# Mixture-of-experts kernel with a recurrent layer: GpSimd's pause between row scatters made twice as wide

## The chip, the cores and the metric

One Trainium2 chip, one core in use. The time is device microseconds (us) of one execution, the median of the runs shown. Five engines run side by side and meet at semaphores: TensorE (PE; its weight loads are PEld), VectorE (DVE), ScalarE (ACT), GpSimd (POOL) and SyncE (SP), which here only issues transfers. DMA moves data between the on-chip buffer and device memory.

## The reference

4096 tokens (32 sequences x 128 steps) of width 128 pass two layers, each added to its input. Cut to what matters:

```python
# layer 0: a polynomial conditioning, then 8 experts, two of them per token
z = cond0(fside, cond, x)
gates, picked = top2(softmax((z @ Wg + bg) / 5))
x = x + sum(gates[e] * (gelu(z @ W1[e] + b1[e]) @ W2[e] + b2[e]) for e in picked)
# layer 1: a recurrent conditioning (128 steps, one after the other), then
# one shared expert and 8 experts, two of them per token
h[t] = tanh(x[t] @ Wx + b + h[t - 1] @ Wh)
w, picked = top2(softmax(layernorm(h) @ gate_w.T))
x = x + swiglu(h, shared) + sum(w[e] * swiglu(h, expert[e]) for e in picked)
```

## The kernel before

**Routing by scatter.** In either layer each token's row (128 values, its gate and its destination) is sent twice, once for each chosen expert, into a buffer in device memory that is sorted by expert (`regions`). POOL does this: one indirect DMA sends 128 rows, so a layer has 64 of these sends (line 515). SP loads them back in 71 tiles of 128 rows, called slots, each of one expert. PE, ACT and DVE compute a slot; DVE ends it with `gate_result` (lines 1035 to 1047), which writes the gated rows into `y_row`, a ring of 12 buffers. POOL sends each slot's rows with one more indirect DMA (line 547) into `results`, in token order. SP loads `results` into `parts` when enough sends have landed, and DVE adds them up (lines 1073 and 1078 in layer 0, 1197 and 1198 at the end).

**Stages.** Layer 0's routing over five groups of blocks; its 71 slots; the recurrent layer in 8 blocks of 16 steps (the stream), which starts on PE behind the last slot; the shared expert's 4 tiles and layer 1's 71 slots; the last additions and the stores. Layer 1's sends of the first six blocks (48) are spread over the stream and have no pause. The others are 8 ahead of the first result, and 8 that alternate with the results of slots 8 to 15.

**POOL's queue.** POOL does its instructions strictly in the order written. Ahead of each send outside the stream stands `rest()`: a memset of a buffer `pause` that nothing reads, and a wait of POOL for its own memset. There are 222: 64 + 71 in layer 0, and 16 + 71 in layer 1.

```python
            def rest():                                                   # lines 502 to 506
                rests[0] += 1
                pool.memset(pause[:, :], 0.0).then_inc(rested, 1)
                pool.wait_ge(rested, rests[0])
...
            for r in range(LAYER_SLOTS[0]):                               # lines 556 to 558
                rest()
                send_result(0, r)
```

**The ring.** `gate_result` of slot r waits until the send of slot r - 12 has landed, and PE's down projection of a slot waits until DVE has read the result two slots before. So DVE, and behind it PE, can be at most 12 slots ahead of what has landed. In layer 1 DVE adds block 0's parts right behind slot 61 (`SUM_AT`), and for that waits until the results of slots 0 to 54 have landed and SP has loaded them.

Of the kernel before, what the change touches and what calls it, by code (L numbers as in the profile page):

```python
# [138 lines left out]
FIRST_OUT = 2  # L139


PAUSE = 128


def b_use(n):
# [66 lines left out]
def build(nc, consts, x, fside_BxS_0, cond_1024, L0_cond_coeffs, L0_ffn_Wg, L0_ffn_bg, L0_ffn_W1, L0_ffn_b1,  # L212
# [5 lines left out]
    with ExitStack() as ctx:  # L218
        def sb(name, shape, dt=F32):
            return ctx.enter_context(nc.sbuf_tensor(name, shape, dt))  # L220
# [80 lines left out]
        picks = rt["pick0"], rt["pick1"]  # L301
        unused, pause = sb("unused", [P, 1]), sb("pause", [P, PAUSE])
        stats, moments = sb("stats", [P, NT, 6]), sb("moments", [P, NT, 2])
# [1346 lines left out]
```

## Time and profile before

| what | us |
|---|---|
| median of 3 runs | 482.11 |
| lowest and highest | 481.46, 489.64 |
| profiled execution | 482.11 |
| its span, first to last instruction | 480.3 |
| outside the span | 1.8 |

The profiled execution has the median's time. Busy time of an engine is not what bounds the kernel by itself: the chain of waits tells which engine's work was released last.

### The profile page before, as it was taken

To read this page: it belongs to the slowest core of one execution; us is meant where nothing else is said; L and a number is where in the kernel's file an instruction comes from. 1 tells how busy PE (TensorE), PEld (TensorE's weight loads), DVE (VectorE), ACT (ScalarE), POOL (GpSimd) and SP (SyncE) were. 2 spreads that over 40 slices of the span, in tenths; PEclk is the share of its full clock that TensorE was granted. 3 is DMA by queue.
4 is the path that set the end of the run, shared out by engine and by line. 5 is a ranking of instruction groups with operands and counts; after the bars stand their busy time and mean duration, and the time that the engine had idled before them with its cause. 6 is when DMAs were issued, how large, how long until landed. Compare 5 with 4: busy or idle time off the path is not lost.

```text
span 480.3 us, 10430 instructions
## 1 busy us (share of the span) xinstructions
PE 407.3 (85%) x2428; PEld 328.7 (68%) x2428; DVE 338.3 (70%) x1299; ACT 205.1 (43%) x660; POOL 330.8 (69%) x511
## 2 busy tenths in 40 slices
PE   3879885669999899769999999997978999999540
PEld 3465654647998787656778888874766888888430
DVE  4788688497887667564787777786878677767472
ACT  1221113405776566433555455443443555555110
POOL 0558788888878888788246666664666788788880
PEclk9898567578999999989999999997998999999775
DMA  5995111135543332451311111112322433331756
GB/s 150 286 329 159 45 49 42 50 89 118 142 104 97 91 95 72 139 171 38 106 60 35 47 39 40 41 40 74 90 73 61 126 107 91 92 90 47 261 167 191
DMA packets 48152, 49.80 MB, mean 104 GB/s; under 512 B 8627, under 2 KB 37246, under 8 KB 47966
## 3 DMA queue, kind: packets, MB, share of 16 engines
q1 hardware_dynamic: 38680, 30.46, 23.6%
q0 software_dynamic: 8640, 17.84, 11.1%
q10 hardware_dynamic: 774, 0.84, 0.6%
q8 instruction: 23, 0.38, 0.4%
q14 instruction: 35, 0.29, 0.2%
HBM read 27.99 MB, written 21.12 MB: 102 GB/s over the span
## 4 chain that ended last, share of the span: by engine, by line
PE 40%; POOL 26%; DVE 14%; issue 9%; DMA 7%; ACT 1%; SPq 1%; DVEq 1%; POOLq 0%; ACTq 0%
PE banks L1265 35%; POOL results L547 16%; POOL regions L515 5%; POOL pause L505 5%; DMA results<-y_row,y_dest 4%; PE banks L1269 4%; DMA parts<-results 2%; DVE stream L806 1%; PE banks L1354 1%; DMA base<-in_x 1%; DVE stream L804 1%; DVE stream L810 1%; DVE y_row L1047 1%; DVE stream L801 1%; DVE base L1197 1%
## 5 line engine op out<-in xcount | busy, mean ns | idle before, releaser
L547 POOL DMA_INDIRECT results<-y_row,y_dest x142 | 140.1, 987 | 44.8 <-POOL pause L505 35.2
L515 POOL DMA_INDIRECT regions<-first_w,pos x64 | 62.2, 972 | 47.0 <-ACT hT L649 28.7
L515 POOL DMA_INDIRECT regions<-parts,pos x64 | 63.3, 989 | 18.1 <-POOL pause L505 17.9
L649 ACT ACTIVATE hT<-banks,pcol 128x32 f32<-128x32 f32 x128 | 36.9, 288 | 57.3 <-PE banks L1265 56.7
L708 ACT ACTIVATE silu_row<-banks 128x256 f32<-128x256 f32 x75 | 28.8, 385 | 69.5 <-PE banks L1265 69.5
L631 ACT COPY act_col<-banks 128x256 f32<-128x256 f32 x146 | 54.1, 370 | 7.3 <-PE banks L1269 6.5
L1269 PE MATMUL banks<-const_sb,act_row 128*128 128x128 f32 x292 | 56.9, 277 | 0.0
L1265 PEld LDWEIGHTS banks<-hT,wh 128*128 128x128 f32 x256 | 39.5, 189 | 23.3 <-ACT hT L649 19.7
L1269 PEld LDWEIGHTS banks<-const_sb,act_row 128*128 128x128 f32 x292 | 41.8, 144 | 18.5 <-issue 2.0
L1265 PE MATMUL banks<-first_w,act_col 128*128 x284 | 45.4, 283 | 9.3 <-DVE y_row L1047 7.8
L505 POOL MEMSET pause<- 128x128 f32 x222 | 48.7, 220 | 5.6 <-issue 5.4
L1143 DVE TENSOR_TENSOR act_row<-silu_row,banks 128x256 f32<-128x256 f32 x75 | 31.4, 420 | 29.4 <-ACT silu_row L708 27.2
L1265 PE MATMUL banks<-hT,wh 128*128 128x32 f32 x256 | 50.4, 279 | 0.0
L1265 PE MATMUL banks<-first_w,state 128*128 x142 | 45.6, 404 | 1.5 <-issue 0.6
L1265 PEld LDWEIGHTS banks<-first_w,act_col 128*128 128x128 f32 x284 | 37.6, 193 | 12.4 <-issue 11.8
L1265 PE MATMUL banks<-wd,act_col 128*128 x284 | 45.0, 283 | 0.9 <-DVE y_row L1047 0.9
L625 ACT ACTIVATE act_row<-silu_row 128x256 f32<-128x256 f32 x71 | 29.6, 417 | 31.9 <-DVE silu_row L1033 29.0
L1265 PE MATMUL banks<-wgu_hi,state_hi 128*128 x71 | 35.8, 504 | 6.2 <-DVE act_row L1143 5.7
L1265 PEld LDWEIGHTS banks<-wd,act_col 128*128 128x128 f32 x284 | 38.7, 198 | 1.3 <-issue 1.1
L1265 PE MATMUL banks<-hT,sw_raw 128*128 128x256 f32 x112 | 38.0, 421 | 0.0
L1044 DVE TENSOR_TENSOR y_row<-banks,first_w 128x128 f32<-128x128 f32 x71 | 20.4, 288 | 23.9 <-DMA results<-y_row,y_dest 17.8
L1033 DVE TENSOR_TENSOR silu_row<-banks,first_w 128x256 f32<-128x256 f32 x71 | 29.6, 417 | 5.8 <-issue 3.1
(192 smaller groups left out, 868.6 us busy)
## 6 DMA issues: line engine op xcount, KB each, us to landing
parts<-results SPq DMA_DIRECT2D x16, 512.0 KB, 3.9
hT<-regions SPq DMA_DIRECT2D x71, 65.0 KB, 1.9
wgu<-regions SPq DMA_DIRECT2D x71, 65.0 KB, 1.8
results<-y_row,y_dest POOLq DMA_INDIRECT x142, 2.4
base<-in_x SPq DMA_DIRECT2D x12, 128.0 KB, 3.2
out<-base SPq DMA_DIRECT2D x20, 64.0 KB
regions<-const_sb SPq DMA_DIRECT2D x18, 65.0 KB
first_w<-in_L_ffn_W SPq DMA_DIRECT2D x1, 1024.0 KB, 8.0
```

Source lines behind the costliest of these rows:

```text
L505: pool.memset(pause[:, :], 0.0).then_inc(rested, 1)
L515: pool.indirect_dma_start(regions[layer], bass.IndirectOffsetOnAxis(ap=poss[layer][q][:, t, k:k + 1], axis=0), hrows[layer][:, q, t, k, :] ...
L547: pool.indirect_dma_start(results[layer], bass.IndirectOffsetOnAxis(ap=y_dest[:, s:s + 1], axis=0), y_row[:, s, :], None).then_inc(results ...
L625: nc.scalar.activation(act_row[:, j % ACT_RING, :], silu_row[:, j % SILU_RING, :], ACT.Gelu).then_inc(slot_act[0], 1)
L631: nc.scalar.copy(act_col[:, j % ACT_RING, :], act_turned_ps[:, j % 2, 0:HID]).then_inc(act_copied[layer], 1)
L649: nc.scalar.activation(hT[:, hcols(n, step_col(s), B)], rnn_ps[:, p, step_col(s):step_col(s) + B], ACT.Tanh, bias=pcol[:, ROW_CB:ROW_CB + ...
L708: nc.scalar.activation(silu_row[:, q % SILU_RING, :], up_ps[:, q % 2, 0:HID], ACT.Silu).then_inc(slot_silu, 1)
L1033: dve.tensor_tensor(silu_row[:, j % SILU_RING, :], up_ps[:, j % 2, 0:HID], b1[:, bass.ds(e * HID, HID)], ALU.add).then_inc(biased, 1)
L1044: link(dve.tensor_tensor(y, result, b2[:, bass.ds(e * D, D)], ALU.add))
L1143: dve.tensor_tensor(act_row[:, q % ACT_RING, :], silu_row[:, q % SILU_RING, :], up_ps[:, q % 2, HID:2 * HID], ALU.mult).then_inc(slot_act[ ...
L1265: return nc.tensor.matmul(dst, w, v, start=start, stop=stop, **kw)
L1269: ins = nc.tensor.transpose(bank[:, t * P:(t + 1) * P], tile, ident)
```

## The change

The buffer `pause` gets 256 columns in place of 128, so each of the 222 memsets writes 128 partitions x 256 values. It has no other effect on an instruction: the order on each engine, all waits and all transfers are as before. The buffer takes 512 bytes more of each partition.

```diff
-PAUSE = 128
+PAUSE = 256
```

## Rows read from the trace of the kernel before

**Rows 1.** The page: busy time of each engine, and the chain's shares by line.
```profile
PE 407.3 (85%) x2428; PEld 328.7 (68%) x2428; DVE 338.3 (70%) x1299; ACT 205.1 (43%) x660; POOL 330.8 (69%) x511
...
PE banks L1265 35%; POOL results L547 16%; POOL regions L515 5%; POOL pause L505 5%; DMA results<-y_row,y_dest 4%; PE banks L1269 4%; DMA parts<-results 2%; DVE stream L806 1%; PE banks L1354 1%; DMA base<-in_x 1%; DVE stream L804 1%; DVE stream L810 1%; DVE y_row L1047 1%; DVE stream L801 1%; DVE base L1197 1%
```

**Rows 2.** Timeline of POOL: start us, us, what; in brackets idle before and releaser.
```profile
27.65 0.20 POOL L505 MEMSET pause<- 128x128 f32 x1 [5.41 <-issue]
...
123.64 0.97 POOL L547 DMA_INDIRECT results<-y_row,y_dest  x1 [0.28 <-DVE y_row L1047]
124.61 0.27 POOL L505 MEMSET pause<- 128x128 f32 x1
125.15 0.96 POOL L547 DMA_INDIRECT results<-y_row,y_dest  x1 [0.28 <-POOL pause L505]
...
126.61 0.97 POOL L547 DMA_INDIRECT results<-y_row,y_dest  x1 [0.28 <-POOL pause L505]
```

**Rows 3.** POOL's groups from 28 to 211 us: count, busy us, mean ns, idle before.
```profile
L515 POOL DMA_INDIRECT regions<-parts,pos x64 | 63.3, 989 | 18.1 <-POOL pause L505 17.9 <-DVE y_row L1047 0.3
L547 POOL DMA_INDIRECT results<-y_row,y_dest x59 | 57.4, 973 | 17.3 <-POOL pause L505 13.6 <-DVE y_row L1047 3.7
L505 POOL MEMSET pause<- 128x128 f32 x123 | 27.1, 220 | 0.1
```

**Rows 4.** The waits: DVE's for landed results, in total, times, longest.
```profile
DVE y_row L1044 <- DMA results<-y_row,y_dest: 17.8, 18, 2.5
```

**Rows 5.** Timelines of POOL and DVE where layer 0's slots end.
```profile
206.99 0.96 POOL L547 DMA_INDIRECT results<-y_row,y_dest  x1 [0.28 <-DVE y_row L1047]
...
210.25 0.29 DVE L1044 TENSOR_TENSOR y_row<-banks,first_w 128x128 f32<-128x128 f32 x1 [2.55 <-DMA results<-y_row,y_dest]
...
212.05 0.29 DVE L1044 TENSOR_TENSOR y_row<-banks,first_w 128x128 f32<-128x128 f32 x1 [0.53 <-PE banks L1265]
...
231.65 1.42 POOL L541 TENSOR_TENSOR rstd<-var,const_sb 128x4 f32<-128x4 f32 x1 [2.04 <-DVE var L833]
```

**Rows 6.** The chain in order of time: start us, us, what.
```profile
211.18 11.71 PE banks L1265 x54
...
310.44 12.68 PE banks L1265 x78
...
443.59 2.24 DMA results<-y_row,y_dest
```

**Rows 7.** Timeline of POOL: the last result for which it waited.
```profile
361.37 0.97 POOL L547 DMA_INDIRECT results<-y_row,y_dest  x1 [2.83 <-DVE y_row L1047]
```

**Rows 8.** POOL's groups from 361 to 469 us.
```profile
L547 POOL DMA_INDIRECT results<-y_row,y_dest x64 | 63.2, 987 | 21.4 <-POOL pause L505 17.1 <-DVE y_row L1047 3.1 <-issue 1.2
L505 POOL MEMSET pause<- 128x128 f32 x71 | 15.6, 219 | 0.1
```

**Rows 9.** Timeline of DVE in layer 1's slots, and its wait for block 0's parts.
```profile
441.47 0.42 DVE L1143 TENSOR_TENSOR act_row<-silu_row,banks 128x256 f32<-128x256 f32 x1 [0.35 <-ACT silu_row L708]
...
442.95 0.42 DVE L1143 TENSOR_TENSOR act_row<-silu_row,banks 128x256 f32<-128x256 f32 x1 [0.36 <-ACT silu_row L708]
...
449.93 0.69 DVE L1197 TENSOR_TENSOR base<-base,parts 128x512 f32<-128x512 f32 x1 [5.88 <-DMA parts<-results]
```

**Rows 10.** POOL's memsets by group; then L505: min/median/max ns.
```profile
L488 POOL MEMSET prow<- 128x128 f32 x1 | 0.2, 205 | 0.3 <-POOLq L1641 0.3
...
L1641 POOL MEMSET const-float32-1.0<- 128x1 f32 x1 | 0.1, 105 | 0.0
L1641 POOL MEMSET const-float32-0.0<- 128x1 f32 x1 | 0.1, 99 | 0.2 <-issue 0.2
...
L505 POOL MEMSET pause<- x222: 194/219/290, 27.7 to 467.8; 128x128 f32 x111
```

**Rows 11.** Timeline of POOL in the stream: a send without a pause ahead.
```profile
258.57 0.95 POOL L515 DMA_INDIRECT regions<-first_w,pos  x1 [0.30 <-issue]
```

**Rows 12.** Timelines: long sends of POOL beside DVE's work at that time.
```profile
219.18 1.31 POOL L547 DMA_INDIRECT results<-y_row,y_dest  x1 [0.28 <-POOL pause L505]
...
215.96 4.90 DVE L1129 TENSOR_TENSOR wgu_lo<-wgu,wgu_hi 128x512 fp32r<-128x512 f32 x8
```

## The prediction

> **What bounds the kernel now.** I read the page first, then the chain of waits, then POOL's own timeline, since the change touches POOL alone. By busy time PE (85%) leads and POOL (69%) is third [rows 1]. That misleads. In the chain's shares by line the two lines of sends and the pause have 16 + 5 + 5 = 26% of the span, so a quarter of the end time is POOL's, in a kernel where POOL computes next to nothing [rows 1]. The chain also says where: it is on PE through the stream, from 211 to 323 us, and on POOL's sends in the two slot stages [rows 6].
>
> POOL's timeline shows why. From 27.65 us on it repeats one pattern: pause 0.22 us, 0.28 us idle, send 0.97 us, so a send every 1.46 us (125.15 to 126.61) [rows 2]. The groups say that this holds all the way from 28 to 211 us: 123 pauses of 220 ns, 64 + 59 sends with means of 989 and 973 ns, and idle time ahead of them of 18.1 + 17.3 = 35.4 us, which is 0.29 us for each [rows 3]. An idle time that is always the same is no wait for another engine, whatever releaser a row names (some name DVE's y_row at that same 0.28 us): POOL always has its next send ready and is saturated. The other side is DVE, which in layer 0 waited 18 times, 17.8 us in total, until a result had landed [rows 4]: the ring of 12 is full, and PE is held behind it. The second such stretch begins at 361.37 us, after the last true wait (2.83 us for DVE's y_row) [rows 7]: 64 results and 71 pauses until 469 us, again with about 0.3 us ahead of each send [rows 8].
>
> **The change, term 1: what one wider pause costs.** Each memset writes 128 more columns. Memsets of one column took 99 and 105 ns, one of 128 columns 205 ns [rows 10]: (205 - 102) / 127 = 0.81 ns a column, so 128 more columns cost 0.104 us. The pause itself has a median of 219 ns, as it mostly begins right behind a send [rows 10]. With all of that taken as slope, (219 - 102) / 127 x 128 = 0.118 us, my upper value in the forecast. The lower value takes the fixed part as 120 ns, somewhat more than either row of one column: (205 - 120) / 127 x 128 = 0.086 us. I take 0.104, because both ends of that slope are undisturbed memsets of the same type. I expect a pause of about 325 ns.
>
> The Trainium skill, in "GPSIMD Engine Reference", section "Elementwise — side-by-side cycle accounting", gives as GpSimd's best case about 1.8 cycles an element at 1.2 GHz. As an estimate by that page 128 columns more would cost 192 ns, and the time would be 482.1 + 192 x 0.192 = 519.0 us. The rows speak against it for a memset: at that price 128 columns alone are 192 of the 205 ns, which leaves 13 ns for what a memset of one column shows as 99 to 105.
>
> **Term 2: does a longer memset move the send?** Yes, and the trace has a case. The pause at 124.61 us took 0.27 us, 0.05 more than usual; the idle time behind it was again 0.28, and the send came 1.51 us after the one before (123.64 to 125.15) where the next came after 1.46 [rows 2]. The 0.28 us follow the memset's end and absorb nothing. Sends without a pause have 0.30 us ahead of them [rows 11], so the pace of 1.46 us is no floor of the sends either.
>
> **Term 3: how many pauses lie on the path, layer 0.** The stream starts on PE at 211.18 us behind slots whose results wait for the ring [rows 6]. DVE resumes at 210.25 us after 2.55 us of waiting for a landed result, and PE's last down projection then makes DVE wait for 0.53 us, before 212.05 [rows 5]. That is slot 67, then 69; slot 68, between them, needed the send of slot 56 to have landed, the one at 206.99 us [rows 5] (59 sends until 211 us, the last two are slots 57 and 58 [rows 3]). Ahead of slot 56's send are 64 + 57 = 121 pauses, all in the saturated stretch. 121 x 0.104 = **12.6 us** later is the stream.
>
> The 14 pauses behind slot 56 are hidden: they delay POOL by 14 x 0.104 = 1.5 us against the stream, and POOL's next work, rstd at 231.65 us, had waited 2.04 us for DVE [rows 5]. 2.04 less the 0.2 to 0.3 of any start is still more than 1.5. The stream itself has no pause and is a chain of PE and ACT, so it moves as a whole.
>
> **Term 4: layer 1.** The 8 scatters and 8 results ahead of 361.37 us have 16 pauses, together at most 1.7 us. They are hidden by the wait of 2.83 us ahead of slot 7's send [rows 7], which was for DVE, not for POOL. From then on 71 pauses are left [rows 8]. POOL's path is unbroken from there to the last send: the 64 results have 21.4 us of idle time ahead of them, 2.8 of it the wait at 361.37 and 1.2 an "issue", which leaves 0.28 us for each of the others [rows 7, 8]. 71 x 0.104 = **7.4 us**.
>
> I checked that DVE and PE follow here and aren't late by another reason. PE's slots come every 1.48 us (441.47 to 442.95) [rows 9], a hair slower than POOL's 1.46, so PE and POOL now run nearly in step, POOL some 7 slots behind (slot 54 is sent at 443.59 us [rows 6], when DVE is at slot 61). With a pause of 0.325 POOL's pace becomes 1.57, it falls behind by 0.1 us a slot, 4 to 5 us over the 46 slots from 8 to 54, three slots more, and touches the ring's limit. That costs nothing of its own, as DVE has to wait at slot 61 anyway for sends 0 to 54 and their load: 5.88 us before [rows 9], about 5.88 again or more after. The last slots need DVE from 449.93 us on [rows 9]; that moves by 55 x 0.104 = 5.7 us, while POOL's backlog moves by more, so POOL stays last.
>
> **The sum.** 121 + 71 = 192 of 222 pauses lie on the path: 192 x 0.104 = 20.0 us. The profiled execution took 482.11 us, of which 480.3 are its span, and is the median of the runs. I forecast 482.1 + 20.0 = **502.1 us**, 4.1% slower; with 0.086 us 498.6, with 0.118 us 504.8.
>
> **Rival 1: the memset's whole time scales with its columns.** Then the one column's 99 ns would be no fixed part, and a pause would take 0.22 us more: 192 x 0.22 = 42 us, 524 us. The 30 hidden pauses would come out too (14 x 0.22 = 3.1 is over the 2.04 us of slack), another 1 or 2 us. For it: the short memsets are back to back and their durations could be all latency. Against it: prow's 205 ns [rows 10]. The page's 519 us belongs here. Chance 0.07.
>
> **Rival 2: not slower, the pause is absorbed.** The mechanism: POOL's 0.28 us behind the memset is the end of something that runs since the send before, the pace is set by that, and the wider memset only eats into the idle time. Up to 0.28 us could be eaten, so the price is between 0 and the full 0.104; it decides where a pause costs less than 9.6 / 192 = 0.050 us. At nothing the time is 482 us. Against it is the one longer memset that moved its send by all of its length [rows 2]; for it, that this is one case of 0.05 us. Chance 0.06.
>
> **Rival 3: a wider spacing relieves the sends.** Some sends take 1.3 us, such as that at 219.18, during DVE's subtraction with two inputs in the buffer [rows 12]. If spacing cured all of them, the means of 989 and 973 [rows 3] and 987 [rows 8] would fall to the usual 970: 64 x 0.019 + 59 x 0.003 + 64 x 0.017 = 2.5 us, and the 1.2 us of "issue" at most: 482.1 + 20.0 - 3.7 = 498.4 us, still slower. With the lower slope it is 494.9. The Trainium skill, "SBUF — State Buffer", section "Who interferes with whom", has a DVE instruction with two inputs there contend with a GpSimd instruction that reads there, and not with one that only writes. The long sends agree with the first half (1.31 us beside L1129 [rows 12]). By that rule the cause is DVE's instruction and no crowding of sends, and a wider memset, which only writes, neither cures nor adds any. Chance 0.03.
>
> **How the numbers follow.** Forecast 0.82, rivals 0.07, 0.06 and 0.03; the last 0.02 is for what I haven't seen and stands for faster. The forecast's own 498.6 to 504.8, widened by rival 3 at the lower end and by 3 us at the upper for pauses that are hidden now and come out and for the runs' spread, makes 495 to 508; rivals 1 and 2 stay outside. About 2% is what a measurement of this kernel tells from no change. Slower by over 2% (491.8): 0.82 + 0.07 + 0.03 = 0.92. Within 2%: 0.06. Faster: 0.02.
>
> **What would show it.** Pauses of 0.32 to 0.33 us; sends 1.57 us apart with 0.28 us idle, from 28 us on; slot 0's send at 123.64 + 64 x 0.104 = 130.3 us; the stream's start on PE at about 223.8; the same length from there to the first slots; the last stretch of POOL longer by 7.4. I am wrong if the pause takes 0.4 us or more, if the idle time behind it shrinks, or if PE's clock falls in layer 0's slots, so that PE is late where POOL was.

## The result, and the profile after

| | before | after |
|---|---|---|
| median, us | 483.28 (4 runs) | 503.99 (4 runs) |
| lowest and highest, us | 481.46, 489.64 | 503.45, 506.09 |
| profiled execution, us | 482.11 | 502.87 |
| its span, us | 480.3 | 501.1 |

The ratio is 1.045, with a 95% interval of 1.0409 to 1.0492: slower by 4.5%. The forecast was 502.1 us with a range of 495 to 508. Ratios, here and below, compare fast executions alone, and of the four of before that leaves out the one of 489.64 us, whose time is over 1.5% above the fastest.

The page of the changed kernel has the same engines in the same order. POOL's busy time is up by 23.0 us from its 330.8 [rows 1], and its memsets, which took 219 ns in the median [rows 10], are now:

```profile
PE 416.6 (83%) x2428; PEld 330.4 (66%) x2428; DVE 341.2 (68%) x1299; ACT 207.3 (41%) x660; POOL 353.8 (71%) x511
...
L505 POOL MEMSET pause<- x222: 301/325/332, 29.2 to 488.7; 128x256 f32 x111
```

325 - 219 = 106 ns more for each. 222 x 0.106 = 23.5 us of POOL's work has become 20.8 us of span. The groups of POOL from 28 to 224 us answer to [rows 3] (count, busy us, mean ns, idle time ahead):

```profile
L515 POOL DMA_INDIRECT regions<-parts,pos x64 | 64.7, 1011 | 18.0 <-POOL pause L505 17.2 <-issue 0.6 <-DVE pos L948 0.3
L547 POOL DMA_INDIRECT results<-y_row,y_dest x58 | 56.0, 965 | 17.0 <-POOL pause L505 6.7 <-issue 6.1 <-DVE y_row L1047 4.2
L505 POOL MEMSET pause<- 128x256 f32 x122 | 39.7, 325 | 6.7 <-issue 6.5
```

The idle time ahead of the 122 sends is 35.0 us, 0.29 us each, as before. So the longer memset ate none of it. POOL's timeline where layer 0's slots end, and the first row of layer 1's last stretch, answer to [rows 5] and [rows 7]:

```profile
222.07 1.00 POOL L547 DMA_INDIRECT results<-y_row,y_dest  x1 [0.28 <-POOL pause L505]
...
246.00 1.04 POOL L541 TENSOR_TENSOR rstd<-var,const_sb 128x4 f32<-128x4 f32 x1
...
375.57 0.96 POOL L547 DMA_INDIRECT results<-y_row,y_dest  x1 [1.86 <-DVE y_row L1047]
```

The send of slot 56 is 15.1 us later than before. POOL still waits for DVE ahead of slot 7's send, 1.86 us in place of 2.83, so the 16 pauses ahead of it are still covered. rstd now starts with no wait at all, where it had waited 2.04 us: that cover is used up, and what came of it is told with the stream below. To see when the stream starts and ends I take ScalarE's first and last tanh, first of the kernel before:

```profile
215.06 0.29 ACT L649 ACTIVATE hT<-banks,pcol 128x32 f32<-128x32 f32 x1 [4.86 <-PE banks L1265]
...
321.80 0.29 ACT L649 ACTIVATE hT<-banks,pcol 128x32 f32<-128x32 f32 x1 [0.50 <-PE banks L1265]
```

and of the changed one:

```profile
228.03 0.29 ACT L649 ACTIVATE hT<-banks,pcol 128x32 f32<-128x32 f32 x1 [2.23 <-issue]
...
336.82 0.29 ACT L649 ACTIVATE hT<-banks,pcol 128x32 f32<-128x32 f32 x1 [0.50 <-PE banks L1265]
```

The span's 20.8 us thus split in three: 13.0 us up to the stream, 2.0 us in the stream (106.7 and 108.8 us long), 5.8 us behind it (158.5 and 164.3 us). The first and the third are the two terms of the sum. The second is taken up below. It is in part luck that 20.8 lies so near the forecast's 20.0: the stream's 2.0 us were not in the sum, and the third part is 1.6 us under its term of 7.4.

One page line is a warning. The chain's shares by engine were PE 40% and POOL 26% before; now they are:

```profile
PE 62%; POOL 12%; DVE 11%; issue 8%; DMA 4%; ACT 1%; SPq 1%; DVEq 0%; POOLq 0%; ACTq 0%
```

POOL's pace is the bound more than before, and its share of the chain has halved. In a second execution of the same kernel (after_again, below) it is 19%. The first one's trace has no landing time for any send of results, and landings are what leads the chain from DVE back to POOL; that this is the reason is not shown. The constant 0.28 us ahead of the sends and the longer memsets say who sets the pace; the chain's share doesn't.

### The profile page after: what moved, and what is told of

The parts are those of the page before. It is cut to its first block, busy times and chain, and to the rows that moved or that the text cites. A ratio compares the mean times of both kernels' runs of the same rounds, so it can differ in the third digit from the quotient of the medians.

```text
span 501.1 us, 10430 instructions
## 1 busy us (share of the span) xinstructions
PE 416.6 (83%) x2428; PEld 330.4 (66%) x2428; DVE 341.2 (68%) x1299; ACT 207.3 (41%) x660; POOL 353.8 (71%) x511
## 4 chain that ended last, share of the span: by engine, by line
PE 62%; POOL 12%; DVE 11%; issue 8%; DMA 4%; ACT 1%; SPq 1%; DVEq 0%; POOLq 0%; ACTq 0%
PE banks L1265 52%; PE banks L1269 7%; POOL regions L515 7%; PE banks L1354 3%; POOL pause L505 3%; POOL results L547 2%; DMA results<-y_row,y_dest 1%; DMA parts<-results 1%; DVE y_row L1047 1%; DMA base<-in_x 1%; DMA regions<-parts,pos 0%; ACT wgu_hi L612 0%; DMA wgu<-regions 0%; DVE base L1197 0%; DVE state_lo L1136 0%
## 5 line engine op out<-in xcount | busy, mean ns | idle before, releaser
L547 POOL DMA_INDIRECT results<-y_row,y_dest x142 | 138.5, 975 | 43.1 <-POOL pause L505 20.9
L515 POOL DMA_INDIRECT regions<-parts,pos x64 | 64.7, 1011 | 18.0 <-POOL pause L505 17.2
L505 POOL MEMSET pause<- 128x256 f32 x222 | 72.2, 325 | 6.8 <-issue 6.5
L1265 PE MATMUL banks<-first_w,act_col 128*128 x284 | 46.5, 286 | 9.0 <-issue 4.3
L1143 DVE TENSOR_TENSOR act_row<-silu_row,banks 128x256 f32<-128x256 f32 x75 | 31.4, 419 | 26.1 <-issue 13.6
L1265 PE MATMUL banks<-first_w,state 128*128 x142 | 46.9, 414 | 2.7 <-issue 1.2
```

Of the source, the lines that this page charges most:

```text
L515: pool.indirect_dma_start(regions[layer], bass.IndirectOffsetOnAxis(ap=poss[layer][q][:, t, k:k + 1], axis=0), hrows[layer][:, q, t, k, :] ...
L547: pool.indirect_dma_start(results[layer], bass.IndirectOffsetOnAxis(ap=y_dest[:, s:s + 1], axis=0), y_row[:, s, :], None).then_inc(results ...
L1143: dve.tensor_tensor(act_row[:, q % ACT_RING, :], silu_row[:, q % SILU_RING, :], up_ps[:, q % 2, HID:2 * HID], ALU.mult).then_inc(slot_act[ ...
L1265: return nc.tensor.matmul(dst, w, v, start=start, stop=stop, **kw)
```

## The experiments

Ten more kernels were run, the changed one again among them. Each comparison is with runs of the kernel before on the same chip in the same session.

| kernel | median us | before us | ratio, 95% interval |
|---|---|---|---|
| wide_first_121 | 495.82 | 483.61 | 1.0256 (1.0200 to 1.0311) |
| wide_middle_30 | 485.82 | 483.61 | 1.0017 (0.9977 to 1.0058) |
| wide_last_71 | 490.87 | 483.61 | 1.0158 (1.0101 to 1.0216) |
| after_again | 505.44 | 483.61 | 1.043 (1.037 to 1.0489) |
| pause_512 | 547.62 | 485.77 | 1.1286 (1.1211 to 1.1361) |
| pause_64 | 472.80 | 485.77 | 0.9727 (0.9664 to 0.9790) |
| pause_1 | 467.54 | 485.77 | 0.9614 (0.9530 to 0.9697) |
| no_pause | 457.09 | 485.77 | 0.9392 (0.9324 to 0.9461) |
| memset_late_wait | 463.12 | 486.06 | 0.9522 (0.9454 to 0.9589) |
| ring_8_wide | 507.93 | 486.06 | 1.0457 (1.0401 to 1.0512) |

### Which pauses cost: three parts of the change, and the whole again

`rests[0]` numbers the pauses from 1 to 222. The buffer has 256 columns in all three; only how much a memset writes differs.

```diff
-                pool.memset(pause[:, :], 0.0).then_inc(rested, 1)
+                wide = 256 if rests[0] <= 121 else 128         # wide_first_121
+                wide = 256 if 121 < rests[0] <= 151 else 128   # wide_middle_30
+                wide = 256 if rests[0] > 151 else 128          # wide_last_71
+                pool.memset(pause[:, 0:wide], 0.0).then_inc(rested, 1)
```

wide_first_121. 

> Only the first 121 pauses (64 of layer 0's routing, 57 of its results, up to slot 56) write 256 columns; the other 101 stay at 128. Theory (POOL is saturated there and all of it reaches the stream's start): 121 x 0.105 = 12.7 us slower than before. Rival (the gap behind the memset or a ring absorbs a part): well under 10 us.

wide_middle_30. 

> Only the 30 pauses between are wide: the last 14 of layer 0, the first 16 of layer 1. Theory (they are hidden behind the stream and behind POOL's wait for DVE): within 1 us of before. Rival (every pause costs, wherever it stands): 30 x 0.105 = 3.2 us slower.

wide_last_71. 

> Only the last 71 pauses are wide, those from the ninth result of layer 1 on. Theory: POOL is the path to the last send, 71 x 0.105 = 7.5 us slower than before. Rival (PE and POOL were in step there, so some of POOL's slack or of the parts' wait hides a part): 3 to 6 us. The three partial kernels should add up to the whole change, about 20 to 21 us.

after_again, the changed kernel itself. 

> The changed kernel once more, on the chip of the three partial ones. Theory: 20.5 to 21.5 us over before, as measured. In its trace DVE ran only 7 slots ahead of POOL's sends in layer 0, where before it ran 10 ahead with its ring full. If that belongs to the change it comes again; if it was that one execution's, DVE is 10 ahead again at the same time of the kernel.

Measured, as the ratio less 1, times 483.6 us: 12.4 us (9.7 to 15.0) for the first 121, 0.8 us (-1.1 to 2.8) for the middle 30, 7.6 us (4.9 to 10.4) for the last 71. They add up to 20.8 us, and the whole change on that chip is 0.043 x 483.6 = 20.8 us. The division into 121, 30 and 71 pauses is confirmed, within these intervals: 121 x 0.106 = 12.8 and 71 x 0.106 = 7.5. The rivals of the first two fall, that of the middle 30 (3.2 us) by little. The last one's rival, 3 to 6 us, is not excluded by the interval alone. The traces speak against it: the time from the last tanh to the end is 158.5 us in before, 158.5, 158.2 and 165.9 in the three, so 7.4 us more in wide_last_71. The first tanh is later by 13.1, 1.9 and 0.5 us. The 1.9 us of wide_middle_30 are no pause's, since its wide ones come later; its sends in the routing had a mean of 1019 ns, 989 before [rows 3].

### How wide: 512, 64 and one column

```diff
-PAUSE = 128
+PAUSE = 512    # pause_512; 64 in pause_64, 1 in pause_1
```

pause_512. 

> All pauses 512 columns wide. Theory (0.82 ns a column, 192 pauses on the path): a pause takes 0.535 us, 192 x 0.316 = 61 us, and of the 30 hidden ones 2 to 5 us come out: 545 to 549 us. Rival (the price isn't linear in the columns): the pause's row departs from 0.535 us.

pause_64. 

> All pauses 64 columns wide. Theory: a pause takes 0.167 us, sends come every 1.41 us as long as POOL is saturated: 121 x 0.052 + 71 x 0.052 = 10 us faster than before, about 473.5 us. Rival (in layer 1 PE's 1.47 us a slot is the bound at once): only layer 0's 6.3 us. Second rival (the sends need the spacing): rows of sends above 0.97 us, and the gain is lost.

pause_1. 

> All pauses one column wide, the wait for the memset still there. Theory: a pause takes 0.10 to 0.12 us, 0.11 less than before: 121 x 0.11 = 13.3 us in layer 0, and in layer 1 the 5.9 us for which DVE waits for block 0's parts, no more: about 19 us faster, 464 us. Rival (crowded sends get longer): the mean of a send rises, gain below 12 us.

The line over each kernel's memsets (min/median/max ns), of pause_512, pause_64 and pause_1:

```profile
L505 POOL MEMSET pause<- x222: 514/538/604, 29.1 to 532.7; 128x512 f32 x111
```
```profile
L505 POOL MEMSET pause<- x222: 141/165/246, 27.8 to 460.6; 128x64 f32 x111
```
```profile
L505 POOL MEMSET pause<- x222: 88/113/219, 29.6 to 452.5; 128x1 f32 x111
```

With 219 and 325 ns that is a straight line from one to 512 columns: (538 - 113) / 511 = 0.83 ns a column on 113 ns. The time went as the sum says: pause_512 is 547.6 us, 62 us over before.

By their ratios pause_64 gained 13.3 us (10.2 to 16.3) and pause_1 18.8 (14.7 to 22.8), for 10 and 19 expected. The totals look right, but the stages don't agree. In pause_1 the first tanh is at 207.01 us, 8.1 us earlier and not 13.3, and behind the stream 7.0 us went for 5.9 expected. Its POOL timeline in the routing stage shows why (idle time and releaser in brackets):

```profile
42.57 0.11 POOL L505 MEMSET pause<- 128x1 f32 x1 [1.32 <-issue]
...
66.33 0.10 POOL L505 MEMSET pause<- 128x1 f32 x1 [1.16 <-issue]
```

Before a pause POOL never waits while it is saturated; here it has caught up with DVE at the borders between groups of blocks and waits for the next positions (DVE ends them at 66.17 us, and POOL goes on at 66.33). Two such waits are 2.5 us, and another 2.0 us went before the first send, at 27.65 us before and 29.62 here, a difference that came in other executions too (29.16 in the profiled one of the changed kernel) and has nothing to do with the width. A saturated engine passes on every added nanosecond, but gives back only down to the next limit.

### What the pause buys: no pause at all, and a pause without its wait

```diff
-                pool.memset(pause[:, :], 0.0).then_inc(rested, 1)
-                pool.wait_ge(rested, rests[0])
```

no_pause. 

> No memset and no wait ahead of any send; all other work as before. Theory: sends every 1.26 us as in the stream, 0.20 us less: 121 x 0.20 = 24 us in layer 0 (there PE's 1.21 us a slot is next) and 6 us in layer 1, about 452 us. Rival (the pause buys something: without it POOL's descriptor work collides with DVE, so that sends or DVE's instructions stretch): sends of clearly over 0.97 us or DVE rows longer than before, and a time above pause_1's.

```diff
-                pool.memset(pause[:, :], 0.0).then_inc(rested, 1)
-                pool.wait_ge(rested, rests[0])
+                half = 128 * (rests[0] % 2)
+                pool.memset(pause[:, half:half + 128], 0.0).then_inc(rested, 1)
+                if rests[0] > 1:
+                    pool.wait_ge(rested, rests[0] - 1)
```

memset_late_wait. 

> Each pause still writes 128 columns (two halves of a buffer of 256 in turn), but POOL waits only for the memset of the pause before, which is long done. It tells what of the pause's 0.20 us is the memset and what the wait for its own end. If the memset's 0.22 us simply adds to the 0.30 us ahead of any send: sends every 1.48 us, time as before. If a send's start-up runs beside the memset and only the wait had kept them in a row: sends every 1.26 us, and the time of the kernel without pauses, 457 us.

POOL's timeline in layer 0's slots, of no_pause:

```profile
150.17 0.96 POOL L545 DMA_INDIRECT results<-y_row,y_dest  x1 [0.30 <-issue]
151.43 0.96 POOL L545 DMA_INDIRECT results<-y_row,y_dest  x1 [0.31 <-issue]
```

and of memset_late_wait:

```profile
149.85 0.96 POOL L549 DMA_INDIRECT results<-y_row,y_dest  x1 [0.17 <-POOL pause L506]
150.81 0.22 POOL L506 MEMSET pause<- 128x128 f32 x1
151.20 0.96 POOL L549 DMA_INDIRECT results<-y_row,y_dest  x1 [0.17 <-POOL pause L506]
```

Without a pause the sends come every 1.26 us and take 0.96 us, no longer than with one. The groups of no_pause over the whole span confirm it; the results' mean is 967 ns, 987 before:

```profile
L545 POOL DMA_INDIRECT results<-y_row,y_dest x142 | 137.3, 967 | 58.7 <-DVE y_row L1045 34.1 <-issue 24.6
L513 POOL DMA_INDIRECT regions<-parts,pos x64 | 63.6, 994 | 28.1 <-issue 28.1
```

So the pause bought nothing in this kernel: no_pause is 457.1 us, 29.5 us (6.1%) faster than before by its ratio, and the fastest of all. Its POOL waits 34.1 us for DVE's rows, and the chain is 74% PE. As in pause_1, layer 0 gave less than its term: the first tanh is at 198.88 us, 16.2 us earlier for 24 expected, since the stream's start then hangs on PE; behind the stream the time fell from 158.5 to 150.0 us, 8.5 us for 6 expected.

memset_late_wait lies between my two expectations: a send every 1.35 us, where before it was 1.46 and without any pause 1.26. Of a pause's 0.20 us the wait for its own end is 0.11 and the memset 0.09, as 0.13 of its 0.22 us run beside the send's start-up. Both expectations missed: neither foresaw a partial overlap.

### Does DVE's lead matter: a shorter ring on the changed kernel

```diff
-PAUSE = 128
+PAUSE = 256
-ROWS_RING, OUT_RING = 18, 12
+ROWS_RING, OUT_RING = 18, 8
```

ring_8_wide. 

> The changed kernel (256 columns) with 8 buffers in the ring of results in place of 12, so DVE and PE can be at most 8 slots ahead of what has landed. Theory (POOL alone sets the pace, and how far ahead DVE runs costs nothing as long as POOL never runs dry): within 2 us of the changed kernel's 504 us. Rival (DVE's and PE's lead matters, so the ring was a bound too): 5 us or more slower.

1.0457 (1.0401 to 1.0512) against 1.045 and 1.043 for the same pauses with the ring of 12: no difference that these intervals can tell, and the rival's 5 us would be 1.055. Its 507.9 us are 3.9 over the changed kernel's 504.0, as before on that chip took 486.1 us and not 483.3. DVE's waits for landed results in its trace are 32.3 us in total, 17.8 before [rows 4]:

```profile
DVE y_row L1044 <- DMA results<-y_row,y_dest: 32.3, 39, 4.0
```

Waiting of DVE, and behind it of PE, that costs nothing, as POOL always has its next send. How many slots DVE is ahead when POOL sends slot 40, from the timelines (results begun, slot 40 among them):

| | layer 0 | layer 1 |
|---|---|---|
| before | 11 | 8 |
| after, profiled execution | 7 | 5 |
| after_again | 11 | 9 |
| ring_8_wide | 7 | 7 |

## Why the prediction was right, and where it was not

**What bounds the kernel.** Right: POOL in the two slot stages and the routing. Evidence is not the chain but that a wider pause is passed on in full (12.4 and 7.6 us) and that a ring a third shorter changes nothing.

**Term 1, a wider pause costs 0.104 us.** Measured 0.106. I had the slope from two rows of one column and one of 128, and it was straight to 512. Rival 1 is refuted. These memsets show 0.83 ns a column, and not the 1.5 ns of the estimate from the Trainium skill, "GPSIMD Engine Reference", section "Elementwise — side-by-side cycle accounting". That is its figure for a loop unrolled by four. For its simplest loop bodies the same section of the Trainium skill has 1.03 cycles an element, by estimate 0.86 ns at 1.2 GHz, and with that the trace agrees within 4%.

**Term 2, all of it reaches the send.** Right: the idle time behind the memset is 0.28 us at 1, 64, 128, 256 and 512 columns. Rival 2 is refuted.

**Term 3, 121 pauses, 12.6 us.** The first tanh moved by 13.0 us, wide_first_121 by 12.4. The way there was less tidy than forecast. Slot 0's send was to be at 130.3 us and is at 133.38: 1.5 us came from the first pause, which began that much later (29.16 for 27.65 us), and 1.4 from sends with a mean of 1011 ns in place of 989. The chain goes to the stream through the send of slot 55, not 56, at 205.52 us before and 220.51 after: 15.0 us later, with 120 pauses ahead of it. The stream followed by only 13.0. Of the 2.0 us between, 0.7 is that DVE took up slot 67, which waits for that send's landing, 4.7 us after it before and 4.0 after. The other 1.3 is TensorE's clock. Before, PE had been idle for 2.52 us, and the granted clock then fell to its lower level (1.2 GHz) from 211.75 to 215.16 us; in the changed kernel PE was idle for 0.41 us and kept 2.4 GHz. PE's rows, and the stretches up to the first tanh (the third number from the end is the granted clock), before:

```profile
211.18 1.81 PE L1265 MATMUL banks<-first_w,act_col 128*128 x8 [2.52 <-DVE y_row L1047]
...
211.10:215.00 3.90, 3.82 (x15) 3.40 (x16) 1.99 (x10) 0.00 (x0) 3.07 (x5) 0.58 0.55 173
```

and after:

```profile
225.47 1.45 PE L1265 MATMUL banks<-first_w,act_col 128*128 x8 [0.41 <-DVE y_row L1047]
...
225.40:228.00 2.60, 2.49 (x15) 2.21 (x16) 1.21 (x6) 0.39 (x2) 2.32 (x4) 1.00 0.40 145
```

So in this pair of executions deviations of 2.9 and 2.0 us nearly cancel, which is luck; the partial kernel's 12.4 us is the better evidence for the size.

**The 30 hidden pauses.** Right within the interval of wide_middle_30, -1.1 to 2.8 us, but "hidden" was not the whole of it. The cover in layer 0 was thinner than I had worked out, as rstd's wait fell from 2.04 us to none. In the changed kernel's execution POOL's lateness then came out in the stream, at 0.8 us; see there.

**Term 4, 71 pauses, 7.4 us.** wide_last_71 gives 7.6. In the profiled pair slot 7's send to slot 70's went from 106.97 to 113.72 us, 6.8 us. Only 5.8 us of it show behind the stream, as slot 7's send itself came 0.8 us sooner after the last tanh, 38.8 us for 39.6, where the granted clock was 0.96 and 0.91. The groups from 375 to 491 us say where the rest is: 64 results at a mean of 973 ns, 987 before [rows 8], which is 0.9 us less. Rival 3 named such a relief, but after_again has 991 and 969 ns in layer 0's stretch, where before had 989 and 973: the means of the sends vary between executions and not with the pause. no_pause, the most crowded, is no worse. Rival 3's premise, that spacing matters to the sends, is refuted.

```profile
L547 POOL DMA_INDIRECT results<-y_row,y_dest x64 | 62.3, 973 | 20.6 <-POOL pause L505 9.2 <-issue 7.3 <-DVE y_row L1047 4.1
L505 POOL MEMSET pause<- 128x256 f32 x71 | 23.1, 326 | 0.1
```

**The step that failed.** I wrote that DVE would wait at slot 61 "about 5.88 again or more" for block 0's parts, and that its lead would grow by three slots to the ring's limit. In the profiled execution the wait fell to 1.33 us, and the lead was 5 slots and not 10. The row of the changed kernel, then that of after_again:

```profile
469.96 0.69 DVE L1197 TENSOR_TENSOR base<-base,parts 128x512 f32<-128x512 f32 x1 [1.33 <-DMA parts<-results]
```
```profile
475.10 0.69 DVE L1197 TENSOR_TENSOR base<-base,parts 128x512 f32<-128x512 f32 x1 [9.39 <-DMA parts<-results]
```

The repeat does what I forecast: 9.39 us of waiting, and a lead in layer 1 that grows from 7 slots at slot 16 to 10 at slot 48. So does wide_last_71, with 9.71 us and the same growth. In the first execution PE and DVE went at 1.57 us a slot in layer 0, only 7 slots ahead, and at 1.63 (slots 24 to 54; 1.48 in the repeat) in layer 1, only 5 ahead, too few for the ring to hold them; its waits of DVE in layer 0 name PE, where after_again names landed results. First the changed kernel, then after_again:

```profile
DVE y_row L1044 <- PE banks L1265: 20.0, 37, 1.3
```
```profile
DVE y_row L1044 <- DMA results<-y_row,y_dest: 27.3, 33, 2.3
```

What slowed PE's and DVE's pipeline in that one execution is open: its trace has no landing times for these transfers, so a late landing can't be told from a stall of PE. It cost nothing that shows: POOL still had its next send ready each time.

**The stream's 2.0 us.** The sum had nothing for it: "it moves as a whole" was the other step that failed. Its length is 106.7 us in before, wide_last_71, pause_64 and pause_1, 106.9 in memset_late_wait, 107.5 to 108.9 in the changed kernel, wide_first_121, wide_middle_30, no_pause, ring_8_wide and pause_512, and 112.3 in after_again. From tanh to tanh the excess has two sources. The first is TensorE's clock. In the changed kernel's stream it is at its lower level for 3.4 us, in before's for 0.1; a step then takes 1.28 us for 0.79, and three such steps make 1.3 us. The whole stream of the changed kernel, then that stretch:

```profile
228.00:337.00 109.00, 108.41 (x673) 85.20 (x673) 78.81 (x350) 54.30 (x170) 65.87 (x74) 0.98 0.15 50
...
260.70:264.10 3.40, 3.40 (x14) 2.97 (x14) 3.03 (x12) 1.29 (x4) 2.63 (x2) 0.50 0.06 20
```

This doesn't go by the pauses: no_pause and ring_8_wide have 1.2 us of it and nothing else, after_again 5.5 us over 13.6 us at that clock. The second source, 0.8 us, is POOL. Its sends of layer 1, late behind the results of layer 0, held up the second rstd (in wide_first_121 the third), and behind it DVE's routing and its line 1087, for which PE waited. The chain of the changed kernel passes there:

```profile
261.44 1.03 POOL regions L515
...
262.50 1.61 POOL rstd L541
...
268.08 0.70 DVE first_w L1087
...
268.83 1.30 PE banks L1265 x10
```

The chain takes this way in four executions, those of the changed kernel, wide_first_121, wide_middle_30 and pause_512, at 0.7 to 1.3 us each, and in none of the other eight. In these four POOL came to the first rstd with no cover left (idle for 0.06 us or less; 0.27 in after_again, 1.1 and more in the rest). How much of the lateness is the 14 pauses' is not separated: wide_first_121 has it with those pauses narrow, and after_again, with all of them wide, does not.

So single executions spread, and the medians, not the two profiles, carry the sizes. The forecast of 502.1 us lacks 1.9 us of the median of 504.0; 192 x 0.002 = 0.4 of it is the pause's 106 ns for 104, and the rest is below what these runs resolve: by the ratio's interval the change costs 19.7 to 23.7 us.

## What to carry to other kernels

An engine whose idle time ahead of each of its instructions is always the same is saturated, whatever its busy share (69% here), its share of the chain or the releaser named: price a change on it by counting its instructions up to the point where the next stage hangs on it, and leave out those that stand ahead of a true wait, but only as far as that wait is long: here 2.04 us of cover were gone after the change, and 0.8 us came out in a stage that has no pause. The way back is not symmetric: added time is passed on in full, saved time only down to the next limit. A delay between transfers should be measured against none at all; here 64 columns, one column and no pause were each faster than 128, by 6.1% without any.

## What the runs showed of the hardware

- A GpSimd memset of 128 partitions in fp32 takes 113 ns and 0.83 ns for each column more (113, 165, 219, 325, 538 ns at 1, 64, 128, 256, 512 columns).
- Indirect sends of 128 rows take 0.96 us on GpSimd at spacings of 1.26 to 1.78 us alike, and follow each other every 1.26 us at the closest seen, 0.30 us of it between two.
- Waiting for the end of GpSimd's own last instruction costs 0.11 us more than waiting for an earlier one: the next send's start-up no longer overlaps that instruction.
- TensorE's granted clock fell to 1.2 GHz behind 2.52 us of idle time of PE, and the same matmuls up to the stream took 1.3 us more than at 2.4 GHz. Inside the stream a step took 1.28 us in place of 0.79 at the lower level.
- DVE's gating instruction of layer 0 (line 1047, one input, both sides in the buffer) rose from a mean of 309 ns before to 404 ns with pauses of 512 columns, while the one of layer 1, which reads PE's result, stayed at 343 and 344. The rows of pause_512:

```profile
L1047 DVE TENSOR_SCALAR y_row<-y_row,hT 128x128 f32<-128x128 f32 x71 | 28.7, 404 | 0.0
L1047 DVE TENSOR_SCALAR y_row<-banks,wgu 128x128 f32<-128x128 f32 x71 | 24.4, 344 | 0.0
```

That fits the Trainium skill, "SBUF — State Buffer", section "Who interferes with whom": a copy or tensor_scalar of DVE between places in the buffer can contend with GpSimd, and one that doesn't use the second port pair can't. The trace agrees: in pause_512 the 58 of these instructions that overlap a memset have a mean of 432 ns, the 13 others 283. It cost no time here, as DVE was waiting for landings anyway.
